# Placing the third maxima pairs of a slot by its local steps, in an attention kernel on eight cores

## The chip, the cores and the metric

The kernel runs on the 8 cores of one Trainium2 chip, four to a die. Every core runs the same program on its own share of the data, and no core waits for another. The metric is the device time of the slowest core in microseconds (us): the median of 3 runs is 858.9, and they lie between 858.85 and 859.25.

## The reference

The input x has 4096 tokens of 256 features. After a layer norm without gain, xn, the output is x + A(xn) + F(xn).

- A is full attention with 16 heads of 16 features: q, k and v from one masked weight, softmax(q k / 16) v over all 4096 keys, then a masked output weight and bias.
- F is two layers of local attention with 8 heads of 64 features: token shift, normed and rotated q and k, windows of 128 tokens that see themselves and the window before, an output product, then token shift, a layer norm, a hidden layer of 682 features gated by an exact gelu, and the product back to 256 features.

## The kernel before, in words

A core owns 512 tokens (its queries) and computes k and v of all 4096. After a first part that builds these come **five phases of 32 slots**. Phases 1 to 4 each run the softmax of one group of four heads: slot jt takes 128 keys, with four score products (`scores`, L766, heads 0 to 3), four exponentials on ScalarE (`exp`, L1126), and the value products of the slot two before (`values`, L778).

The exponential needs each row's maximum. Phase p (0 to 3) therefore also computes the maxima that phase p+1 subtracts. Their unit of work is the **maxima pair**: two products of 128x512 into a pair of PSUM banks (`max_scores`, L719, matmul L742) and one VectorE reduction over both (`max_reduced`, L1400, reduction L1404). A phase has 64 pairs, and `max_of_slots` says how many stand in each slot. In the middle phases 1 to 3 `spread_over(1, 28)` spreads them evenly over slots 1 to 27: two or three a slot, with a third pair in slots 3, 6, 9, 11, 14, 17, 19, 22, 25 and 27. Slots 28 to 31 hold none; in them the maxima are finished, negated and split, and stored as extra rows of the next phase's queries by a DMA from SP's queue (`load_max_rows`). In phases 1 and 2 SP first issues 32 loads of inputs for later maxima (`load_k_max`, L474, `load_q_max`, L481), the last 24 of which wait for the phase's last pair.

F is cut into **local steps** and these are laid over all slots (`places`): none or one in a slot, sometimes two. A step is written t.r, tile t and step r. What the kinds load:

- r = 0, 1, 3, 4: transposes and q, k, v products on TensorE, up to 2 us; r = 2 and 7 have no TensorE work; r = 7 has two elementwise passes on VectorE; r = 8 and 9 transpose q and k.
- units: one pair of heads of the local attention, on all engines.
- z, the steps after the units: z0 output product; z1 layer norm statistics, root and scaling on VectorE (`normed_stats`, `normed_root`, L1509 to L1531); z2 TensorE transposes the normed tile (`h_transposed`, L914); z3, z4 and z5 hidden layer, TensorE bound; z6 gelu on ScalarE; z7 and z8 gating on VectorE and the product back; at the end of z8 VectorE writes x, which the next tile's r = 3 needs.

Within a slot the order is written out by hand. TensorE: scores 0 and 1, local quarter 0, first pair, values, quarter 1, scores 2 and 3, second pair, quarter 2, third pair, quarter 3 (L1052 to L1069). VectorE: quarter 0, reduction, quarter 1, reduction, quarter 2, reduction, quarter 3. The first and second pair of a slot go to one pair of banks, and each waits until every earlier pair is reduced (L729). The third pair goes to the banks of the slot's scores and waits for the slot's four exponentials instead (L727); the next slot's scores then take the other banks (`swapped`) and wait for the second reduction (L762). In this document "3.19" is slot 19 of phase 3, and n is its number of pairs.

Of the kernel before, what the change touches and what calls it, by code (L numbers as in the profile page):

```python
# [35 lines left out]
NHG = H // HG  # L36
# [3 lines left out]
NK = N // P  # L40
# [9 lines left out]
MAXP = HG * QW * NC // 2  # L50
# [40 lines left out]
def modes(t):  # L91
    return TILES[t][1]
# [7 lines left out]
def attended(t):  # L100
    return [i for i in windows(t) if modes(t)[i] >= ATTN]


def fed(t):
    return modes(t)[1] == FULL


def short(t, i):
    return (TILES[t][0], TILES[t][2][i]) in SHORT


def units(t):

    return [(i, pairs) for i in attended(t)
            for pairs in ([range(PAIRS)] if short(t, i) else [range(p, p + 1) for p in range(PAIRS)])]
# [29 lines left out]
UNITS_AT, QUARTERS = 9, 4  # L145


def after_units(t):
    return UNITS_AT + len(units(t)) + 2
# [59 lines left out]
def steps_in_slot(s):  # L209
    return STEPS_AT[(NC - 1) * PLACES + s]  # L210
# [5 lines left out]
def spread_over(first, stop, total=MAXP):  # L216

    n = stop - first
    return [0] * first + [total * (k + 1) // n - total * k // n for k in range(n)] + [0] * (NK - stop)


def max_of_slots(phase):

    if phase == 0:
        return spread_over(0, 29, MAXP - EARLY)
    if phase == NHG:
        return [0] * NK
    return spread_over(1, 28)


NEGATED_AT, TRANSPOSED_AT, SPREAD_AT = 28, 29, 3
# [2 lines left out]
def max_parts(phase, jt):  # L234
    n = max_of_slots(phase)
    done = EARLY if phase == 0 else 0
    return list(range(done + sum(n[:jt]), done + sum(n[:jt + 1])))


def swapped(phase, jt):  # L240

    return 1 <= phase < NHG and sum(n == 3 for n in max_of_slots(phase)[:jt]) % 2 == 1


def slot_of_max(phase, i):
    n, jt = max_of_slots(phase), 0
    while i >= n[jt]:
        i, jt = i - n[jt], jt + 1
    return jt, i
# [1516 lines left out]
```

How the kernel before makes its waits and increments, by code:

```python
def after(eng, semaphore, count):  # L266
    if count > 0:
        eng.wait_ge(semaphore, count)
# [185 lines left out]
        @block.sync  # L455
# [42 lines left out]
                sp.dma_start(v_in[:, k % 2], v_tiles[:, hg, quarter * KQT * VT:(quarter + 1) * KQT * VT]).then_inc(d_v[k % 2], 16)  # L498
            def load_max_rows(hg):
                for part in range(3):
                    sp.dma_start(q_stage[KROWS + part:KROWS + part + 1, hg % 2].rearrange("o h (w p) -> o (h w) p", p=P),
                                 m_parts[:, part, :]).then_inc(d_q[hg % 2], 16)
            for c in range(NC):
                for s, (sc, q, t) in enumerate(SPLITS):
                    if sc == c:
                        sp.wait_ge(v_p3, s + 1)
                        dst = q_parts[:, P * t:P * t + P, :] if q else k_parts[:, P * t:P * t + P, c * CQ:(c + 1) * CQ]
                        sp.dma_start(dst.rearrange("t p n -> p t n"), parts[:, s % SPARE]).then_inc(d_parts[s % SPARE], 16)
                sp.wait_ge(a_vt, 2 * c + 2)
                sp.dma_start(v_tiles[:, :, c * QW * VT:(c + 1) * QW * VT], v_tmp[c % 2].rearrange("p g w n -> p g (w n)")).then_inc(d_vt[c % 2], 16)
                if c == NC // 2:
                    for b in range(SPARE):
                        sp.wait_ge(d_parts[b], 16 * stored(split_of[c, False, 0], b))
                    for hp in range(2):
                        load_k_max(0, hp, range(0, NC // 2), d_km_half[0])
                    load_q_max(0)
```

## Time and profile before

| | us |
|---|---|
| median of 3 runs | 858.9 |
| the profiled execution's own time | 864.09 |
| its span, on its slowest core, core 4 | 862.3 |
| spans of its eight cores | 850.9 to 862.3 |
| TensorE matmul busy on core 4 | 750.2 (87%) |
| VectorE busy | 510.1 (59%) |
| ScalarE busy | 480.1 (56%) |

The profile shows core 4. Busy shares are means over stages with different limits; what a slot costs is read from that slot. Here a slot is taken from its first score product to the next slot's, and the windows view gives each engine's busy time in it. A matmul's busy time includes its pipeline, so that a TensorE busy in the whole of a slot may still have room. The granted TensorE clock (PEclk) is 1.00 at 2.4 GHz and 0.50 at 1.2 GHz; a window that holds both shows the mean.

### The profile page before, as it was taken

How to read it: one execution, taken by the hardware profiler on the slowest of the kernel's cores; microseconds unless marked ns; L12 is line 12 of the kernel's file. 1: busy time of each engine (PE TensorE's matmuls, PEld its weight loads, DVE VectorE, ACT ScalarE, POOL GpSimd, SP SyncE). 2: the span in 40 equal slices, each digit the busy share in tenths (PEclk: the TensorE clock that was granted, in tenths of full speed). 3: DMA queues.
4: the chain of work that ended last, by engine and by line, in shares of the span. 5: the costliest groups of instructions: out<-in, count | busy, mean ns of one | idle time of the engine just before them, and what ended most of it. 6: DMA issues, size and time to landing. Idle time of an engine off the chain costs nothing.

```text
span 862.3 us, 10968 instructions; the slowest of 8 cores (850.9 to 862.3 us)
## 1 busy us (share of the span) xinstructions
PE 750.2 (87%) x3882; PEld 319.4 (37%) x3882; DVE 510.1 (59%) x846; ACT 480.1 (56%) x986; POOL 155.2 (18%) x172
## 2 busy tenths in 40 slices
PE   4897989796978888999879878889997989899987
PEld 2464545432444332334333223223333432333434
DVE  6675676768855648875454786657777553421201
ACT  1664543231445645776573565577764565889672
POOL 3112252023220023210002031231120002421000
PEclk9999877786699999999998999999999999999999
DMA  7769567200340020527513030663301020320000
GB/s 200 235 178 230 130 190 154 50 1 5 56 63 1 14 36 1 141 27 117 109 65 82 1 62 1 86 101 65 50 16 34 3 36 16 84 49 2 1 0 25
DMA packets 37085, 58.60 MB, mean 68 GB/s; under 512 B 6375, under 2 KB 25191, under 8 KB 35747
## 3 DMA queue, kind: packets, MB, share of 16 engines
q1 hardware_dynamic: 31798, 43.87, 25.3%
q0 software_dynamic: 2064, 10.88, 4.7%
q10 hardware_dynamic: 3168, 3.15, 1.5%
q8 instruction: 31, 0.51, 0.3%
q14 instruction: 24, 0.20, 0.1%
HBM read 46.03 MB, written 11.80 MB: 67 GB/s over the span
## 4 chain that ended last, share of the span: by engine, by line
PE 62%; DVE 16%; ACT 9%; issue 7%; POOL 2%; DMA 2%; SPq 2%; ACTq 0%; DVEq 0%; POOLq 0%
PE ps L778 12%; PE ps L766 10%; DVE maxima L1404 9%; PE ps L742 7%; PE ps L932 7%; PE ps L830 6%; ACT arena L1126 4%; PE ps L945 4%; PE ps L867 3%; PE ps L891 2%; PE ps L900 2%; PE ps L879 2%; DMA k_stage<-in_x 1%; PE ps L863 1%; PE ps L1007 1%
## 5 line engine op out<-in xcount | busy, mean ns | idle before, releaser
L1404 DVE TENSOR_REDUCE maxima<-ps 128x2 f32<-128x1024 f32 x256 | 310.6, 1223 | 153.1 <-PE ps L742 152.8
L1126 ACT ACTIVATE arena<-ps 128x512 f32<-128x512 f32 x512 | 276.5, 600 | 162.1 <-PE ps L766 160.6
L766 PE MATMUL ps<-q_stage,k_stage 99*128 99x512 bf16 x512 | 161.2, 391 | 22.1 <-ACT arena L1126 12.6
L742 PE MATMUL ps<-k_max,q_max 64*128 64x512 bf16 x512 | 105.5, 411 | 42.9 <-DVE maxima L1404 32.9
L778 PE MATMUL ps<-arena,v_stage 128*32 128x512 f32 x1024 | 139.0, 616 | 0.0
L766 PEld LDWEIGHTS ps<-q_stage,k_stage 99*128 99x128 bf16 x512 | 35.7, 98 | 172.5 <-ACT arena L1126 93.4
L830 PE MATMUL ps<-wqkv,xT 128*128 128x512 f32 x148 | 78.7, 659 | 9.2 <-ACT kT L1102 4.6
L742 PEld LDWEIGHTS ps<-k_max,q_max 64*128 64x128 bf16 x512 | 24.7, 94 | 137.6 <-DVE maxima L1404 88.2
L646 POOL TENSOR_TENSOR arena<-arena,tab 128x256 f32<-128x256 f32 x48 | 33.8, 732 | 212.0 <-issue 184.7
L680 POOL TENSOR_TENSOR e_sb<-e_sb,rsum 128x512 f32<-128x512 f32 x38 | 39.4, 1038 | 166.4 <-DVE rsum L1496 166.4
L932 PE MATMUL ps<-e_sb,w 128*128 128x256 f32 (+3 forms) x240 | 61.1, 399 | 2.0 <-ACT e_sb L1182 2.0
L932 PEld LDWEIGHTS ps<-e_sb,w 128*128 128x128 f32 (+1 forms) x240 | 43.1, 197 | 18.2 <-issue 6.9
L1000 PE MATMUL ps<-arena 128*128 128x512 f32 x72 | 38.0, 658 | 5.7 <-DVE k_stage L1382 3.0
L830 PEld LDWEIGHTS ps<-wqkv,xT 128*128 128x128 f32 x148 | 28.6, 205 | 37.9 <-issue 36.8
L1159 ACT ACTIVATE e_sb<-ps,nmax 128x256 f32<-128x256 f32 x76 | 35.4, 478 | 9.8 <-DVE nmax L1490 9.8
L1102 ACT ACTIVATE arena<-ps 128x1024 f32<-128x1024 f32 (+1 forms) x29 | 25.3, 879 | 22.4 <-PE ps L715 14.8
L632 POOL TENSOR_TENSOR arena<-arena,rn 128x512 f32<-128x512 f32 x13 | 14.0, 1075 | 127.3 <-DVE rn L1352 109.2
L1490 DVE TENSOR_REDUCE nmax<-ps 128x2 f32<-128x512 f32 x38 | 26.0, 685 | 14.8 <-PE ps L867 14.8
L778 PEld LDWEIGHTS ps<-arena,v_stage 128*32 128x32 f32 x1024 | 20.3, 109 | 37.4 <-issue 25.2
L1007 PE MATMUL ps<-arena 128*128 128x256 f32 x128 | 33.7, 411 | 0.2 <-ACT v_in L1102 0.2
L945 PE MATMUL ps<-w,arena 128*128 128x256 f32 (+3 forms) x120 | 33.4, 412 | 0.0
L652 POOL TENSOR_TENSOR arena<-arena,tab 128x512 f32<-128x512 f32 x24 | 31.8, 1344 | 1.9 <-PE ps L945 1.9
(149 smaller groups left out, 748.2 us busy)
## 6 DMA issues: line engine op xcount, KB each, us to landing
k_stage<-k_parts SPq DMA_DIRECT2D x96, 128.0 KB, 5.7
k_parts<-k_stage SPq DMA_DIRECT2D x16, 384.0 KB, 5.3
k_max<-k_parts SPq DMA_DIRECT2D x48, 128.0 KB, 5.9
v_in<-v_tiles SPq DMA_DIRECT2D x16, 256.0 KB, 6.1
k_stage<-in_x ACTq DMA_DIRECT2D x6, 512.0 KB, 6.5
wqkv<-in_wqkv POOLq DMA_DIRECT2D x2, 1536.0 KB, 12.5
w<-in_w POOLq DMA_DIRECT2D x2, 1364.0 KB, 11.7
v_tiles<-v_in SPq DMA_DIRECT2D x4, 512.0 KB, 6.0
```

Source lines behind the costliest of these rows:

```text
L680: g.tensor_tensor(e_sb[:, u % 2], e_sb[:, u % 2], rsum[:, u % 2].unsqueeze(2).to_broadcast([P, 2, ST]), ALU.mult).then_inc(g_en, 1)
L742: ins = mm(ps[:, bank + rg, :], q_max[r, hg % 2, hp, w * P:w * P + P], k_max[r, hp, ch * CQ:ch * CQ + CQ], start=True, stop=True)
L766: mm(ps[:, score_bank(hg, jt, h), :], k_stage[0:KALL, k % RING, h, at:at + P], q_stage[0:KALL, hg % 2, h, :], start=True, stop=True).then_ ...
L778: ins = mm(ps[VE * h:VE * h + VE, ACC, :], v_stage[:, k % 2, jt % KQT, VE * h:VE * h + VE], probs[:, e % PROBS, :], start=(jt == 0), stop= ...
L830: ins = mm(ps[:, F0 + b, :], (xT0, xT1)[kk][:, i * P:i * P + P], wqkv[:, kk, b * INNER:(b + 1) * INNER], start=(kk == 0), stop=(kk == 1))
L932: ins = mm(ps[0:k, F0 + (2 * p + j) % 3, (m % 2) * ST + lo:(m % 2) * ST + ST], w1[:, kk, at:at + k], hT[:, kk, lo:], start=(kk == 0), stop ...
L945: ins = mm(ps[lo:P, F2, w * D:w * D + D], uT[0:k, m, w * P + lo:w * P + P], w2[0:k, m, :], start=(m == 0), stop=(m == MT - 1))
L1000: ins = mm(ps[:, split_bank(s), :], wT[:, kk, at:at + P], xnT[:, c % 2, kk, :], start=(kk == 0), stop=(kk == 1))
L1007: ins = mm(ps[:, V_BANK, (w % 2) * D:(w % 2) * D + D], xnT[:, c % 2, kk, w * P:w * P + P], wT[:, kk, 2 * D:3 * D], start=(kk == 0), stop=( ...
L1126: nc.scalar.activation(probs[:, e % PROBS, :], ps[:, score_bank(hg, jt, h), :], ACT.Exp).then_inc(a_exp, 1)
L1159: ins = nc.scalar.activation(e_sb[:, u % 2, j, :], ps[:, F0 + j, 0:ST], ACT.Exp, bias=nmax[:, u % 2, j:j + 1], accum_out=esum[:, u % 2, j: ...
L1404: v.tensor_reduce(maxima[:].rearrange("p (r x) c -> p r x c", r=2)[:, :, hp * QW + w, ch:ch + 1], ps[:, bank:bank + 2, :], AX.X, ALU.max). ...
```

## The change

The slots of the third pairs in phases 1 to 3 are now chosen by the local steps there. A slot beside z1 or z2 (a layer norm) has one pair; all others from 1 to 27 have two; and the pairs that are left are spread over the slots that `roomy` accepts: r = 0, 1, 3, 4, the steps with a unit's exponentials (r = 10 to 17), and z0, z3, z4, z5, z7 and z8. Phase 1 begins in slot 0. Each phase keeps its 64 pairs. A third pair comes to 1.2, 1.4, 1.7, 1.8, 1.18, 1.20, 1.23, 1.24, to 2.1, 2.2, 2.5, 2.8, 2.10, 2.24, 2.26, and to 3.4, 3.5, 3.8, 3.12, 3.16, 3.20, 3.23, 3.26. It leaves 1.3, 1.6, 1.9, 1.14, 1.17, 1.19, 1.22, 1.25, then 2.3, 2.11, 2.14, 2.17, 2.19, 2.25, 2.27, and 3.3, 3.6, 3.14, 3.17, 3.25. The layer norms: 1.0 and 1.1 go from 0 and 2 pairs to 1 and 1, 3.18 and 3.19 from 2 and 3 to 1 and 1. (The layer norm between phases 1 and 2 lies in slots without pairs.) Of the slots that lose a third pair, 2.3, 2.11, 2.19, 2.27, 3.3, 3.14 and 3.17 have no local step.

```diff
+def roomy(t, r):
+
+    k, z = r - UNITS_AT, r - after_units(t)
+    return r in (0, 1, 3, 4) or 0 <= k - 1 < len(units(t)) or (fed(t) and z in (0, 3, 4, 5, 7, 8))
+
+
+def maxima_by_work(phase):
+
+    first = 0 if phase == 1 else 1
+    here = [steps_in_slot(phase * NK + jt) for jt in range(NK)]
+    n = [2 if first <= jt < 28 else 0 for jt in range(NK)]
+    for jt in range(first, 28):
+        if any(fed(t) and r - after_units(t) in (1, 2) for t, r in here[jt]):
+            n[jt] = 1
+    room = [jt for jt in range(1, 28) if n[jt] == 2 and any(roomy(t, r) for t, r in here[jt])]
+    more = MAXP - sum(n)
+    for k in range(more):
+        n[room[(2 * k + 1) * len(room) // (2 * more)]] += 1
+    assert sum(n) == MAXP and max(n) == 3 and n.count(3) % 2 == 0
+    return n
+
+
+MAX_OF_SLOTS = {phase: maxima_by_work(phase) for phase in range(1, NHG)}
+
+
 def max_of_slots(phase):
 
     if phase == 0:
         return spread_over(0, 29, MAXP - EARLY)
     if phase == NHG:
         return [0] * NK
-    return spread_over(1, 28)
+    return MAX_OF_SLOTS[phase]
```

## Rows read from the trace of the kernel before

**Rows 1.** The cores view: span and mean granted clock of three cores.
```profile
core 0: 857.0 us, clock 0.952
core 4: 862.3 us, clock 0.932
core 6: 850.9 us, clock 0.962
```
**Rows 2.** The page's costliest groups: busy us, mean ns, idle before and releaser.
```profile
L1404 DVE TENSOR_REDUCE maxima<-ps 128x2 f32<-128x1024 f32 x256 | 310.6, 1223 | 153.1 <-PE ps L742 152.8
...
L742 PEld LDWEIGHTS ps<-k_max,q_max 64*128 64x128 bf16 x512 | 24.7, 94 | 137.6 <-DVE maxima L1404 88.2
```
**Rows 3.** Windows, core 4: slots without local step, 3.21 (n=2), 2.11 (n=3). Columns first.
```profile
core 4: us, PE busy (x) PEld busy (x) DVE busy (x) ACT busy (x) POOL busy (x), PEclk, DMA share, GB/s
674.01:676.94 2.93, 2.78 (x18) 0.65 (x16) 1.33 (x2) 2.47 (x6) 0.00 (x0) 1.00 0.02 6
484.89:489.00 4.11, 3.17 (x20) 0.67 (x18) 2.52 (x3) 2.17 (x4) 0.00 (x0) 1.00 0.00 0
```
**Rows 4.** Windows, core 4: 2.2 (z4, n=2), 1.3 (z4, n=3), units 1.23 (n=2), 1.25 (n=3).
```profile
427.17:433.43 6.26, 6.26 (x33) 3.62 (x32) 2.79 (x3) 3.73 (x8) 0.00 (x0) 1.00 0.00 0
271.68:278.36 6.68, 6.68 (x35) 3.62 (x34) 2.45 (x2) 3.95 (x9) 0.00 (x0) 1.00 0.01 2
377.52:382.34 4.82, 4.82 (x37) 1.83 (x35) 4.07 (x6) 3.78 (x10) 1.04 (x1) 1.00 0.18 28
387.15:392.19 5.04, 5.04 (x39) 1.94 (x37) 3.34 (x5) 3.77 (x10) 1.04 (x1) 1.00 0.84 175
```
**Rows 5.** Windows, core 4: layer norm slots 3.18, 3.19, and 1.0 with 1.1.
```profile
654.59:658.39 3.80, 3.65 (x21) 1.34 (x21) 3.04 (x6) 1.74 (x4) 0.00 (x0) 1.00 0.00 0
658.39:666.05 7.66, 4.00 (x22) 1.17 (x23) 6.82 (x21) 3.30 (x7) 0.00 (x0) 1.00 0.00 0
255.60:263.47 7.87, 4.62 (x21) 2.11 (x21) 5.43 (x21) 4.33 (x8) 0.00 (x0) 0.99 0.11 33
```
**Rows 6.** Timeline of 3.19, core 4: start, us, engine, line, operation, [idle before, releaser].
```profile
662.40 0.41 DVE L1531 TENSOR_SCALAR hn<-ps,mv,rstd 128x128 f32<-128x128 f32 x1
...
664.34 0.39 PE L742 MATMUL ps<-k_max,q_max 64*128 64x512 bf16 x2 [2.27 <-DVE maxima L1404]
...
664.66 0.65 PE L914 MATMUL ps<-mats,hn 128*128 128x128 f32 x4
```
**Rows 7.** Windows, core 4: gelu and after, 3.25 with 3.26 (n=3, 2), 2.5 (n=2), 2.6 (n=3).
```profile
693.46:709.27 15.81, 13.23 (x59) 5.30 (x59) 10.11 (x16) 8.99 (x14) 0.00 (x0) 1.00 0.11 20
...
444.16:451.00 6.84, 3.42 (x22) 1.00 (x21) 4.12 (x8) 6.68 (x11) 0.53 (x1) 1.00 0.45 171
451.00:460.52 9.52, 9.52 (x34) 3.61 (x35) 4.67 (x6) 2.65 (x5) 0.00 (x0) 0.82 0.07 26
```
**Rows 8.** Windows, core 4: z8 in 1.8 (n=2) and 3.27 (n=3); 1.9 with 1.10.
```profile
305.00:310.92 5.92, 5.77 (x30) 2.69 (x29) 1.34 (x2) 2.66 (x5) 3.36 (x5) 1.00 0.40 60
709.27:716.36 7.09, 6.16 (x31) 2.78 (x31) 2.51 (x3) 3.83 (x6) 4.53 (x6) 1.00 0.00 1
310.92:322.87 11.95, 9.93 (x43) 2.67 (x43) 7.75 (x8) 5.75 (x11) 1.86 (x2) 1.00 0.00 0
```
**Rows 9.** Windows, core 4: 1.14 with 1.15 (r = 7), 2.17 to 2.20, 2.24 to 2.27.
```profile
337.17:346.20 9.03, 6.09 (x37) 1.33 (x35) 8.05 (x7) 4.14 (x9) 6.61 (x8) 1.00 0.00 0
509.91:527.94 18.03, 15.64 (x137) 5.40 (x137) 13.97 (x14) 11.71 (x24) 1.03 (x1) 1.00 0.29 44
542.63:562.16 19.53, 17.34 (x80) 4.83 (x80) 13.38 (x13) 11.35 (x20) 5.22 (x6) 1.00 0.70 94
```
**Rows 10.** Timeline of SP's issues, core 4: before phase 1, and at phase 2's end.
```profile
215.41 33.03 SPq L474 DMA_DIRECT2D k_max<-k_parts  x16
...
561.90 4.44 SPq L474 DMA_DIRECT2D k_max<-k_parts  x8
...
573.82 1.78 SPq L502 DMA_DIRECT2D q_stage<-m_parts  x3
```
**Rows 11.** Windows, core 4: 40 us of the part before the phases.
```profile
165.00:205.00 40.00, 35.10 (x124) 15.34 (x123) 29.61 (x43) 12.31 (x21) 5.71 (x7) 0.81 0.00 1
```

## The prediction

> **What bounds the kernel now.** The cores view comes first: the spans lie within 1.3% of each other [rows 1], so one core stands for all, and the step to 858.9 is made at the end. The page's groups come next: a reduction takes 1.22 us, VectorE waits 153 us for maxima products, and TensorE's loads for these products wait 88 us for reductions [rows 2]. Two engines hand one pair of banks back and forth, and neither is full over the span. So the question is asked slot by slot, in the windows view.
>
> There a third pair has two prices. In a slot without local step it makes 2.93 us into 4.11, 1.18 us, which is one reduction, while TensorE is busy for 3.17 [rows 3]. In a hidden layer slot it makes 6.26 into 6.68, and beside a unit 4.82 into 5.04 [rows 4]: 0.42 and 0.22 us, TensorE's own time, with the reduction under local work. The evenly spread third pairs pay both prices, wherever they fall. The dearest place is the layer norm: 3.18 and 3.19 take 11.46 us with TensorE busy for 7.65 [rows 5]. The timeline shows why: the normed tile is ready at 662.8, but TensorE transposes it at 664.66, as the slot's second pair stands ahead of the transposes and waits for a reduction that VectorE makes after the norm [rows 6].
>
> **The change, part by part.** Every phase keeps 64 pairs; products and reductions stay the same, and only waits can go. A price taken from two rows of the same local step is called matched; what a neighbouring slot gives or takes is said.
>
> Layer norm 3.18 and 3.19, five pairs to two. One reduction stands ahead of the statistics instead of two around them, so the norm ends some 7.1 us after 3.18 begins (8.2 now); nothing is ahead of the transposes (0.65 us): together 7.8 us. **-3.7.** What is late next is VectorE's norm itself; with no gain from the earlier norm it would be -1.9.
>
> Layer norm 1.0 and 1.1: there the norm was not delayed; now one reduction stands ahead of the statistics (+1.2 us on the norm) and the second pair goes from ahead of the transposes. These cancel: 7.87 us [rows 5] becomes 8.0. **+0.1**, bounds -0.5 and +1.3. The inputs of that earlier pair are issued from 215 us on, 40 us ahead [rows 10].
>
> Gelu and after (z6, then z7): 15.81 us with three pairs and then two. With two and three it is what 2.5 and 2.6 show: 6.84, and 9.52 under a clock of 0.82, TensorE busy throughout, hence 9.52 x 0.82 = 7.8 at full clock, taken as 8.0 [rows 7]. Two such places, 1.6 and 3.25, gain 1.0 each. 2.5 itself gets a third pair: 7.26 + 8.55 + 0.42 against 14.85, +1.4. **-0.6**, bounds +1.4 and -1.0.
>
> The seven slots without local step: at 1.18 each [rows 3] they would give 8.3. But a third pair is the last thing of its slot, and an empty slot behind a slot that now has one waits for that reduction before its first pair: 1.9 with 1.10, a loaded slot with three and an empty one with two, takes 11.95 us [rows 8], and its empty part 3.79 instead of 2.93. So 2.19, 3.3 and 3.14 count in full, 3.6 together; 2.3, 2.11, 2.27 and 3.17, whose slot before gets a third, count 0.3 to 0.65, 2.1 together. **-5.7**, bounds -3.0 and -8.3.
>
> r = 7 (1.14, 2.14): VectorE is busy for 8.05 of 9.03 us in 1.14 and 1.15 [rows 9], and a reduction less is 1.0 to 1.2 of them. **-2.0.**
>
> r = 9 (1.17, 2.17): the third pair delays the unit's maximum behind it; 1.1 each out of the 18.03 us of 2.17 to 2.20 [rows 9]. **-2.2.** The pair that leaves 1.9 for 1.8: in 3.27 a third pair beside z8 costs 7.09 - 5.92 = 1.17 [rows 8], yet 1.9 waits for z8's result anyway, and 1.9 and 1.10 then have no backlog: **-1.2** net. 2.25 has a third pair before it in 2.24, so only **-0.5** of the 19.53 us of 2.24 to 2.27 [rows 9].
>
> Other slots that lose one: one hidden layer slot and four unit slots, 0.42 + 4 x 0.22. **-1.3.**
>
> The slots that gain one, apart from 1.7, 1.8, 2.5 and 3.26 above: six hidden layer slots 6 x 0.42 = 2.5, with three empty slots behind them that wait 0.35 each, 1.05; six full units 6 x 0.22 = 1.3; 1.18 and 3.4, beside a first unit where less TensorE work covers it, 0.5 each; 2.8, 2.10, 2.24, 2.26 and 3.16, 1.6 together by the prices above. **+7.4**; the empty slots 1.21 (later) and 1.26 and 3.7 (earlier) change it by -0.3.
>
> No DMA moves, but SP waits for pairs: at phase 2's end 24 loads go out from 561.9 on and the rows of the maxima from 573.8 to 575.6 [rows 10], before phase 3 can start. The last pair stays in slot 27, as far from the slot's end within some 0.3 us. **+0.2.** The added wait, a third pair's for the fourth exponential, has quarter 3 of TensorE and the next slot's scores behind it; the matched rows contain it.
>
> Sum: -3.7 + 0.1 - 0.6 - 5.7 - 2.0 - 2.2 - 1.2 - 0.5 - 1.3 + 7.4 - 0.3 + 0.2 = **-9.8 us**. Against the profiled execution's 864.1 this is 854.3. That execution is above the median because core 4 ran part of the time before the phases at a granted clock of 0.81 [rows 11], where the change does nothing; the slots of the middle phases are what the sum uses. So it goes off the median as it stands: 858.9 - 9.8 = 849.1, said as **849.0**.
>
> **The rivals.** *Little of it comes.* If the empty slots give back only half (2.9), because third pairs at the end of loaded slots are reduced in them, 2.5 costs its 1.4 and 1.6 and 3.25 give 1.0 together, and 1.9 and 2.25 give nothing: -3.7 + 0.1 + 0.4 - 2.9 - 2.0 - 2.2 - 1.3 + 7.3 = -4.3, **854.6**. For it: 1.10's 3.79 us. Against: half of the empty slots have no new third pair before them. 0.13.
>
> *Slower: the third pair stops TensorE in the loaded slots.* It stands between quarters 2 and 3 and waits for the slot's last exponential, which ScalarE makes after the local step's own work; what is queued behind, half of a product and the next scores, is then late. The 23 added pairs cost 7.4 and what stands beside z7 and z8, some 0.35 each; what is removed gives about 17. From 17/23 = 0.74 us a pair the change loses. At z8's 1.17 [rows 8] it would be 23 x 1.17 - 17 = +10, **869**. For it: that row. Against: the hidden layer and unit rows, which are most of the 23 [rows 4]. 0.05.
>
> *The clock rises less often or falls more.* Stalls bring the clock down: in 2.6, behind a slot in which TensorE was busy for half of the time, it is at 1.2 GHz for part of the slot, and this costs 9.52 - 7.8 = 1.7 us [rows 7]. If the filled stalls of 3.19, 1.14 or 3.3 save one or two of these on the slowest core: 849 - 1.7 to 3.4, **845.6 to 847.3**. 0.08. None is in the forecast, since the gelu's stall stays and the slowest of eight cores counts.
>
> *Denser products, lower clock throughout.* Core 4 had 0.81 in every part of 40 us, busy for 35.1 [rows 11]: 35.1 x 0.19 = 6.7 us lost. Were the middle phases to draw this for some 58 us, the gain would be gone: **858.9**, and no faster. Against: no stretch of the middle phases holds it in this trace (2.2 and 1.3, with no gap in TensorE's work, are at 1.00 [rows 4]), and the change adds no product. 0.04. The Trainium skill, "TensorE: Matmul & The Clock Gate", section "Seeing it yourself", says that a current limit takes a whole die to 13/16 of the clock once three of its cores run dense matmuls, which speaks against packing them. The trace agrees on the figure, 0.81, but not on the whole die: core 6, of core 4's die, has the highest mean clock of these rows [rows 1].
>
> **How the numbers follow.** Forecast 0.70, the four rivals 0.13, 0.05, 0.08 and 0.04. A measurement of this kernel can tell 0.2%, 1.7 us, from no change. Faster takes the forecast, the first and the third rival, 0.91; no change the fourth, 0.04; slower the second, 0.05. The range reaches down to 844, two low-clock stretches less and the empty slots at their upper bound in part, and up to 855, the first rival; 0.09 lies in the cases above it, the rest in the tails.
>
> **What would show it.** After: 3.18 with 3.19 near 7.8 us and the transposes right behind the norm; slots without local step near 2.9 to 3.8 us and none at 4.1; hidden layer slots with three pairs 0.4 longer and unit slots 0.2; 1.0 with 1.1 still near 8; VectorE's idle before reductions down. Wrong would be: 1.17 or so in many loaded slots, empty slots that stay near 4, phase 3 starting no earlier within its last slots' chain, or a middle phase with a clock of 0.81.

## The result, and the profile after

The changed kernel takes **850.07 us** (median of 6 runs, 848.26 to 851.81); the kernel before took 859.08 in the same comparison. The ratio is **0.9896**, with a 95% interval of 0.9876 to 0.9917: 8.9 us faster. In some executions several cores run at a lower clock (0.92 to 0.93 instead of 0.96, in norm_only) and take longer; ratios leave these out, so the experiments below are told in ratios. The profiled execution took 848.26 us. Three of its cores in the cores view:

```profile
core 2: 843.0 us, clock 0.961
core 4: 846.4 us, clock 0.957
core 5: 846.5 us, clock 0.957
```

No core shows the 0.81 of [rows 11] any more, and the clocks are as far apart as 0.957 and 0.961. The page, on core 5, has in its costliest groups (the changed kernel's lines stand 25 further down: L742 is L767, L1404 is L1429):

```profile
L1429 DVE TENSOR_REDUCE maxima<-ps 128x2 f32<-128x1024 f32 x256 | 311.2, 1222 | 142.2 <-PE ps L767 141.4
...
L767 PEld LDWEIGHTS ps<-k_max,q_max 64*128 64x128 bf16 x512 | 24.7, 94 | 130.5 <-DVE maxima L1429 86.9
```

Against [rows 2], which are of core 4, VectorE waits 11.4 us less for maxima products (141.4 against 152.8); the work is the same. Where this shows is read slot by slot in the windows view of core 5: 1.2, 1.8, 1.9 with 1.10, 1.14 with 1.15, then 2.3, 2.5, 2.6, 2.19, and 3.18 to 3.21.

```profile
core 5: us, PE busy (x) PEld busy (x) DVE busy (x) ACT busy (x) POOL busy (x), PEclk, DMA share, GB/s
253.53:262.99 9.46, 9.20 (x35) 4.68 (x34) 2.62 (x3) 4.13 (x9) 0.00 (x0) 0.73 0.00 0
294.65:301.74 7.09, 6.16 (x32) 2.78 (x31) 2.51 (x3) 3.83 (x6) 4.53 (x6) 1.00 0.33 51
301.74:311.24 9.50, 9.27 (x41) 2.59 (x41) 6.49 (x7) 4.69 (x10) 0.68 (x1) 1.00 0.00 0
325.54:333.55 8.01, 5.87 (x34) 1.30 (x33) 7.02 (x6) 4.24 (x9) 6.61 (x8) 1.00 0.00 0
421.31:425.10 3.79, 2.85 (x18) 0.58 (x17) 2.89 (x4) 2.25 (x6) 0.00 (x0) 1.00 0.00 0
431.99:439.69 7.70, 3.78 (x23) 1.09 (x22) 3.12 (x5) 7.11 (x11) 0.53 (x1) 0.99 0.50 181
439.69:450.87 11.18, 10.82 (x36) 4.06 (x35) 6.81 (x10) 2.17 (x4) 0.00 (x0) 0.70 0.01 1
505.36:508.90 3.54, 3.03 (x17) 0.66 (x17) 2.75 (x4) 2.17 (x5) 0.78 (x1) 1.00 0.00 0
639.45:643.52 4.07, 3.50 (x21) 1.24 (x19) 3.19 (x6) 2.16 (x5) 0.00 (x0) 1.00 0.00 0
643.52:647.48 3.96, 3.13 (x19) 1.04 (x19) 3.58 (x18) 2.60 (x5) 0.00 (x0) 1.00 0.00 0
647.48:655.10 7.62, 6.94 (x36) 3.53 (x33) 3.37 (x3) 4.13 (x9) 0.00 (x0) 1.00 0.00 1
655.10:658.89 3.79, 2.85 (x18) 0.57 (x16) 2.56 (x3) 2.25 (x6) 0.00 (x0) 1.00 0.01 4
```

Four things are to be seen. The layer norm, 3.18 with 3.19, takes 8.03 us instead of 11.46 [rows 5]. The loaded slot 1.8 pays 1.17 for its third pair and 1.9 with 1.10 give 2.45 back [rows 8]. The slot without local step 3.21 went from 2.93 [rows 3] to 3.79, though its own two pairs did not change. And 2.5 with 2.6 take 18.88 us instead of 16.36 [rows 7], at a clock of 0.70 in 2.6.

The timeline of core 5 shows the second half of this. First the way from the norm to the hidden layer in 3.19 and 3.20 (L1556 the norm, L939 the transposes, L1207 ScalarE's scaled copy, L957 the hidden layer), then 3.20's third pair, its reduction, and 3.21's first pair:

```profile
646.53 0.40 DVE L1556 TENSOR_SCALAR hn<-ps,mv,rstd 128x128 f32<-128x128 f32 x1
...
646.99 0.66 PE L939 MATMUL ps<-mats,hn 128*128 128x128 f32 x4 [0.74 <-DVE hn L1556]
...
647.68 1.02 ACT L1207 ACTIVATE e_sb<-ps,ln_gb 128x256 f32<-128x256 f32 x2 [0.52 <-PE ps L939]
...
648.75 1.99 PE L957 MATMUL ps<-e_sb,w 128*128 128x256 f32 x8 [0.68 <-ACT e_sb L1207]
...
654.78 0.39 PE L767 MATMUL ps<-k_max,q_max 64*128 64x512 bf16 x2
...
655.21 1.23 DVE L1429 TENSOR_REDUCE maxima<-ps 128x2 f32<-128x1024 f32 x1 [1.02 <-PE ps L767]
...
656.50 0.39 PE L767 MATMUL ps<-k_max,q_max 64*128 64x512 bf16 x2 [0.79 <-DVE maxima L1429]
```

The transposes now follow the norm within 0.1 us of its end. But the hidden layer then waits 0.68 us for ScalarE's copy, which earlier lay under 3.19's remaining work. In 3.21 the first pair waits 0.79 us for a reduction that belongs to the slot before.

One more reading is needed, since the cores differ. For each slot take the shortest of its eight lengths: on cores where nothing disturbs a slot, it repeats within 0.02 us. The sums, in us:

| phase | shortest, before | after | mean core, before | after |
|---|---|---|---|---|
| 1 | 160.9 | 159.3 | 163.9 | 159.5 |
| 2 | 157.1 | 157.6 | 158.7 | 158.0 |
| 3 | 154.1 | 151.7 | 157.1 | 153.0 |
| sum | 472.0 | 468.5 (-3.5) | 479.6 | 470.4 (-9.2) |

The shortest slots are 3.5 us apart. The other 5.7 is what slots cost beyond their shortest, and 5.25 of it stands in slots that ran at 1.2 GHz for a part on some cores before (1.1, 1.2, 1.7, 1.9, 1.14 to 1.16, 2.5, 2.6, 2.9, 3.20, 3.26); 3.3 with 3.4 and 2.31 give 1.25, and 3.28 with 3.29, slower after on four cores, take 0.75 back.

This is not yet the split between order of work and clock. 1.2 and 2.6 ran at 1.2 GHz for a part on all eight cores in both kernels, so their shortest lengths hold it too, and 2.6 had more of it after: 6.5 us a core against 4.1. The clock changes in the traces, added up, make 22.2 us a core at 1.2 GHz in phases 1 to 3 before and 16.2 after, 6.0 less. In the windows of before_fill below, a slot at the lower clock is longer by about its length times (1 - PEclk): 1.65, 1.46 and 1.68 us measured, 1.67, 1.74 and 1.68 by this product. Time at 1.2 GHz, a PEclk of 0.50, then costs half of itself, and 6.0 us less of it are worth 3.0. So by estimate some 3.0 of the 9.2 us are the clock's, and some 6.2 are waits that the order of work took away. Whole executions agree: span times (1 - granted clock) is 37.3 us a core in the mean of the 45 executions of the kernel before that the experiments' ratios use, and 34.4 in the 6 of the changed kernel.

### The profile page after: what moved, and what is told of

The parts are those of the page before. It is cut to its first block, busy times and chain, and to the rows that moved or that the text cites. A ratio compares the mean times of both kernels' runs of the same rounds, so it can differ in the third digit from the quotient of the medians.

```text
span 846.5 us, 10967 instructions; the slowest of 8 cores (843.0 to 846.5 us)
## 1 busy us (share of the span) xinstructions
PE 736.0 (87%) x3882; PEld 311.7 (37%) x3882; DVE 510.7 (60%) x846; ACT 479.1 (57%) x986; POOL 155.3 (18%) x172
## 3 DMA queue, kind: packets, MB, share of 16 engines
q10 hardware_dynamic: 3168, 3.15, 1.5%
## 4 chain that ended last, share of the span: by engine, by line
PE 62%; DVE 17%; ACT 10%; issue 7%; POOL 2%; DMA 1%; SPq 0%; ACTq 0%; DVEq 0%; POOLq 0%
PE ps L803 13%; PE ps L791 11%; DVE maxima L1429 9%; PE ps L767 7%; PE ps L957 7%; PE ps L855 6%; ACT arena L1151 5%; PE ps L970 4%; PE ps L925 2%; PE ps L892 2%; PE ps L916 2%; DMA k_stage<-in_x 1%; PE ps L904 1%; PE ps L1032 1%; PE ps L888 1%
## 5 line engine op out<-in xcount | busy, mean ns | idle before, releaser
L1429 DVE TENSOR_REDUCE maxima<-ps 128x2 f32<-128x1024 f32 x256 | 311.2, 1222 | 142.2 <-PE ps L767 141.4
L791 PE MATMUL ps<-q_stage,k_stage 99*128 99x512 bf16 x512 | 163.0, 392 | 19.1 <-ACT arena L1151 12.2
L767 PE MATMUL ps<-k_max,q_max 64*128 64x512 bf16 x512 | 102.7, 400 | 38.5 <-DVE maxima L1429 31.5
L855 PE MATMUL ps<-wqkv,xT 128*128 128x512 f32 x148 | 72.9, 617 | 7.9 <-ACT kT L1127 4.6
L767 PEld LDWEIGHTS ps<-k_max,q_max 64*128 64x128 bf16 x512 | 24.7, 94 | 130.5 <-DVE maxima L1429 86.9
L957 PE MATMUL ps<-e_sb,w 128*128 128x256 f32 (+3 forms) x240 | 59.1, 388 | 2.7 <-ACT e_sb L1207 2.7
L957 PEld LDWEIGHTS ps<-e_sb,w 128*128 128x128 f32 (+1 forms) x240 | 41.0, 187 | 18.4 <-issue 6.6
L855 PEld LDWEIGHTS ps<-wqkv,xT 128*128 128x128 f32 x148 | 26.9, 193 | 34.1 <-issue 33.2
L1127 ACT ACTIVATE arena<-ps 128x1024 f32<-128x1024 f32 (+1 forms) x29 | 25.3, 880 | 21.0 <-PE ps L740 11.7
L1032 PE MATMUL ps<-arena 128*128 128x256 f32 x128 | 34.4, 417 | 0.2 <-ACT v_in L1127 0.2
L1032 PEld LDWEIGHTS ps<-arena 128*128 128x128 f32 x128 | 26.9, 213 | 13.2 <-issue 6.8
```

The lines of the kernel that those rows point to most:

```text
L767: ins = mm(ps[:, bank + rg, :], q_max[r, hg % 2, hp, w * P:w * P + P], k_max[r, hp, ch * CQ:ch * CQ + CQ], start=True, stop=True)
L791: mm(ps[:, score_bank(hg, jt, h), :], k_stage[0:KALL, k % RING, h, at:at + P], q_stage[0:KALL, hg % 2, h, :], start=True, stop=True).then_ ...
L855: ins = mm(ps[:, F0 + b, :], (xT0, xT1)[kk][:, i * P:i * P + P], wqkv[:, kk, b * INNER:(b + 1) * INNER], start=(kk == 0), stop=(kk == 1))
L957: ins = mm(ps[0:k, F0 + (2 * p + j) % 3, (m % 2) * ST + lo:(m % 2) * ST + ST], w1[:, kk, at:at + k], hT[:, kk, lo:], start=(kk == 0), stop ...
L1032: ins = mm(ps[:, V_BANK, (w % 2) * D:(w % 2) * D + D], xnT[:, c % 2, kk, w * P:w * P + P], wT[:, kk, 2 * D:3 * D], start=(kk == 0), stop=( ...
L1429: v.tensor_reduce(maxima[:].rearrange("p (r x) c -> p r x c", r=2)[:, :, hp * QW + w, ch:ch + 1], ps[:, bank:bank + 2, :], AX.X, ALU.max). ...
```

## The experiments

Ten kernels, each as a ratio to the kernel before on the same chip; us is (ratio - 1) x 859. The slot sums are of phases 1 to 3, as above, and the last column is the mean of eight cores.

| kernel | ratio, interval | us | shortest | mean | us at 1.2 GHz |
|---|---|---|---|---|---|
| before | 1 | 0 | 472.0 | 479.6 | 22.2 |
| changed | 0.9896, 0.9876 to 0.9917 | -8.9 | 468.5 | 470.4 | 16.2 |
| p1_only | 0.9948, 0.9931 to 0.9964 | -4.5 | 470.7 | 475.0 | 17.5 |
| p2_only | 0.9997, 0.9987 to 1.0007 | -0.3 | 474.4 | 479.7 | 25.6 |
| p3_only | 0.9970, 0.9945 to 0.9994 | -2.6 | 470.9 | 476.2 | 19.6 |
| filler | 0.9980, 0.9969 to 0.9991 | -1.7 | 473.5 | 477.4 | 20.1 |
| norm_only | 0.9968, 0.9947 to 0.9990 | -2.7 | 470.6 | 475.0 | 17.9 |
| followed | 0.9865, 0.9841 to 0.9889 | -11.6 | 463.6 | 466.9 | 15.8 |
| followed_fill | 0.9825, 0.9802 to 0.9849 | -15.0 | 459.9 | 463.2 | 6.0 |
| after_fill | 0.9887, 0.9850 to 0.9925 | -9.7 | 464.4 | 468.9 | 9.4 |
| before_fill | 0.9940, 0.9921 to 0.9958 | -5.2 | 469.6 | 473.3 | 8.1 |
| followed_fill2 | 0.9815, 0.9794 to 0.9835 | -15.9 | 460.0 | 463.3 | 5.5 |

**One phase at a time: p1_only, p2_only, p3_only.** The new placement holds in one phase, the even spread in the other two:

```diff
-MAX_OF_SLOTS = {phase: maxima_by_work(phase) for phase in range(1, NHG)}
+MAX_OF_SLOTS = {phase: maxima_by_work(phase) if phase == 1 else spread_over(1, 28) for phase in range(1, NHG)}
```

> The new placement in phase 1 alone, phases 2 and 3 spread evenly as before. By the prediction's own terms phase 1 gives -3.0 us, all of it in slots at full clock. The rival reading of the two traces: the slots on undisturbed cores give only -1.6 us in phase 1, and the rest comes from stretches at half clock that no longer happen behind 1.9 and 1.14 (10.6 us a core at half clock in phase 1 before, 6.8 after), another -1.9. So both expect some -3 to -3.5 us in the total, but the first expects the slots' shortest lengths to carry it, the second expects them to carry half, with no half clock in 1.9 and 1.14 on any core.

> The new placement in phase 2 alone. The prediction's terms give -1.8 us for phase 2. The undisturbed slots of the two traces give +0.6 (what 2.11, 2.19, 2.27 and the like give back is paid again by empty slots behind loaded slots with three pairs and by 2.5 and 2.6), and the half clock at 2.9 that goes is worth -0.8 on the mean core. So the first theory expects -1.8 us (ratio 0.998), the second no change within 0.5 us.

> The new placement in phase 3 alone, which holds the layer norm 3.18 and 3.19. The prediction's terms give -5.1 us, all in slots at full clock. The undisturbed slots of the two traces give -2.4, and the half clock that goes behind 3.3, in 3.20 and in 3.26 is worth some -2 on the mean core. So the first expects -5.1, the second -4 to -4.5, with 3.20 at full clock on every core.

Phase 1 alone gives 4.5 us, 1.5 of it in its own shortest slots and 4.4 on its mean core: 1.9 stands at 6.57 and 1.14 at 3.79 us on all eight cores at the full clock. The time at 1.2 GHz in this phase fell from 10.7 to 6.8 us a core, so by the price above some 2 of the 4.4 are the clock's. Phase 2 alone gives nothing that can be measured (0.1 us in its shortest slots). Phase 3 alone gives 2.6 us, 2.4 in its shortest slots. Its 3.20 was to run at the full clock everywhere and did not: it took 7.62 us on five cores and 9.3 on cores 2, 5 and 7, at a clock near 0.82. So an emptied stall makes the half clock rarer, and not impossible. The three parts add up to 7.4 us, which the interval of the whole allows.

**Work that nobody needs: filler.** Before's placement; 16 score products are made again in front of stalls, which adds 3.5 us of TensorE work.

```diff
+REPEATS = {(3, 19, 3): 6, (1, 14, 1): 2, (1, 9, 1): 4, (2, 9, 1): 4}
...
-                mm(ps[:, score_bank(hg, jt, h), :], k_stage[0:KALL, k % RING, h, at:at + P], q_stage[0:KALL, hg % 2, h, :],
-                   start=True, stop=True).then_inc(t_s, 1)
+                for again in range(REPEATS.get((hg + 1, jt, h), 0) + 1):
+                    ins = mm(ps[:, score_bank(hg, jt, h), :], k_stage[0:KALL, k % RING, h, at:at + P], q_stage[0:KALL, hg % 2, h, :],
+                             start=True, stop=True)
+                ins.then_inc(t_s, 1)
```

> The kernel before with nothing moved, and 16 score products made again into the same bank in places where TensorE waits anyway: six in 3.19, four each in 1.9 and 2.9, two in 1.14. If the clock falls because of the stalls and these falls cost time, TensorE does 3.5 us more work and yet the half clock goes from 1.9, 2.9 and 3.20 on every core (3.20 then 6.30 us on all cores instead of 6.30 to 7.99; 1.9 and 2.9 some 8.2 to 8.4 instead of 8.16 to 9.86), and the total falls by 1.5 to 3 us. If stalls matter only by their own length, every slot keeps its length or grows by up to 0.2 us for each repeated product that does not fit, and the total is the same or up to 3 us longer.

1.7 us less, with more work. 1.9 and 2.9 stand at 8.16 on all cores at the full clock, where they were up to 9.8; 1.15 went to the half clock on all cores instead (3.94 to 4.82 us on the mean core), and 2.12 on four. 3.20 was to be at 6.30 on all cores as well, and was on five; it took 7.96 to 7.99 on cores 2, 5 and 7.

**The layer norm alone: norm_only.** Before's spread, the two layer norms with one pair a slot, the three freed third pairs in 3.5, 3.8 and 3.12.

```diff
+MAX_OF_SLOTS = {
+    1: maxima_by_list(0, (3, 6, 9, 11, 14, 17, 19, 22, 25, 27), (0, 1)),
+    2: maxima_by_list(1, (3, 6, 9, 11, 14, 17, 19, 22, 25, 27), ()),
+    3: maxima_by_list(1, (3, 5, 6, 8, 9, 11, 12, 14, 17, 22, 25, 27), (18, 19)),
+}
```

(`maxima_by_list` takes the first slot, the slots with three pairs and those with one; the others up to 27 have two.)

> Before's even spread, with the layer norm part alone: 1.0 and 1.1 hold one pair each, 3.18 and 3.19 one each, and the third pairs of phase 3 stand in 3, 5, 6, 8, 9, 11, 12, 14, 17, 22, 25, 27. Theory (the forecast's own term): 3.18 with 3.19 at 8.0 us instead of 11.45, 3.20 back at 6.3 to 6.9 with its two pairs and at the full clock, three third pairs moved to units at 0.2 to 0.5 each, 1.0 with 1.1 +0.3: 1.5 to 2.5 us less in the shortest slots, and the time 1.5 to 4 us under before. Rival (3.20 pays it back, since TensorE now reaches the hidden layer's first step before ScalarE has prepared its operand): 3.20 stands above 7.0 us with two pairs as well, and the time is under 1.5 us better.

2.7 us less. The windows of 3.19 and 3.20 on core 5:

```profile
core 5: us, PE busy (x) PEld busy (x) DVE busy (x) ACT busy (x) POOL busy (x), PEclk, DMA share, GB/s
649.65:653.63 3.98, 3.13 (x19) 1.04 (x20) 3.60 (x18) 2.60 (x5) 0.00 (x0) 1.00 0.00 0
653.63:660.83 7.20, 6.52 (x34) 3.53 (x32) 3.37 (x3) 3.92 (x8) 0.00 (x0) 1.00 0.01 3
```

3.20 has two pairs, as before, the full clock, and takes 7.2 us where before's shortest was 6.30: the rival of this run holds as to the slot (above 7.0); as to the time the interval, 0.9 to 4.6 us, leaves both open. The layer norm's 3.4 us come with 0.9 behind them, 0.68 of it the wait for ScalarE's copy that the timeline of the changed kernel shows.

**Third pairs only in front of loaded slots: followed.** The layer norm part stays; the third pairs stand beside local steps whose next slot has a local step too, as far as there are such.

```diff
+    1: maxima_by_list(0, (3, 7, 8, 11, 18, 19, 22, 23, 24, 27), (0, 1)),
+    2: maxima_by_list(1, (1, 4, 6, 8, 9, 18, 20, 21, 22, 27), ()),
+    3: maxima_by_list(1, (4, 5, 6, 8, 9, 11, 12, 13, 15, 22, 26, 27), (18, 19)),
```

> The layer norm part as in the changed kernel; third pairs only beside local steps that are followed by a slot with a local step, as far as there are such: phase 1 in 3, 7, 8, 11, 18, 19, 22, 23, 24, 27, phase 2 in 1, 4, 6, 8, 9, 18, 20, 21, 22, 27, phase 3 in 4, 5, 6, 8, 9, 11, 12, 13, 15, 22, 26, 27. Theory (the forecast's mis-sized step is the empty slot behind a loaded slot with three pairs, 0.86 us where 0.35 was taken, together with z6 and 3.20): the empty slots 1.5, 2.3, 2.11, 2.25, 3.17, 3.21, 3.24 go from 3.79 to 2.9, 2.5 with 2.6 goes back to 16.4 or less, 3.20 to 6.3 to 7.2; phases 1 to 3 are 13 us shorter than before in the shortest slots (the changed kernel: 3.5), and the time is 840 to 846. Rival (a third pair costs its place about the same wherever it stands, and what the empty slots get back appears in the loaded ones): the shortest slots stay within 2 us of the changed kernel's, and the time at 848 to 851.

11.6 us less, some 847.5 us: between the theory's 840 to 846 and the rival's 848 to 851, and the interval touches both. The slots tell them apart. Windows on core 0: 1.2, 2.3, 2.6, 2.20, 3.13, 3.15.

```profile
core 0: us, PE busy (x) PEld busy (x) DVE busy (x) ACT busy (x) POOL busy (x), PEclk, DMA share, GB/s
252.45:261.68 9.23, 8.97 (x33) 4.69 (x32) 2.96 (x4) 3.92 (x8) 0.00 (x0) 0.70 0.00 0
418.77:421.70 2.93, 2.79 (x17) 0.64 (x16) 1.32 (x2) 2.46 (x6) 0.00 (x0) 1.00 0.00 0
435.43:444.94 9.51, 9.51 (x34) 3.61 (x35) 4.67 (x6) 2.60 (x5) 0.00 (x0) 0.82 0.01 2
504.50:510.01 5.51, 4.77 (x54) 2.24 (x55) 4.32 (x4) 3.09 (x6) 0.00 (x0) 1.00 0.00 0
617.03:621.92 4.89, 4.25 (x32) 1.51 (x30) 4.14 (x6) 3.78 (x10) 1.04 (x1) 1.00 0.00 0
625.23:630.27 5.04, 4.30 (x30) 1.64 (x31) 3.85 (x4) 3.08 (x6) 0.00 (x0) 1.00 0.17 24
```

The seven empty slots did what the theory says: 2.3 is back at 2.93, and so are 1.5, 2.11, 2.25, 3.17, 3.21 and 3.24 (2.92 to 2.96): the empty slot's 0.86 us is the price of the slot in front of it. The shortest slots are 8.4 us under before, not 13, above all because a third pair beside 2.20, 3.13 and 3.15 cost a whole reduction, 1.03 to 1.15 us, and 2.18, 2.4 and 2.22 lost 0.5 to 1.0. What these six wait for was not taken apart.

**The half clock: before_fill, followed_fill, followed_fill2, after_fill.** Products are made again in front of the stalls that bring 1.2 GHz: scores as in filler, and in 2.5 the second pair.

```diff
+REPEATS = {(1, 1, 1): 8, (2, 10): 10, (1, 9, 1): 4, (1, 14, 1): 2, (2, 9, 1): 4, (3, 19, 3): 6}   # before_fill
+REPEATS = {(1, 1, 1): 8, (2, 11): 5}                               # followed_fill, after_fill
+REPEATS = {(1, 1, 1): 8, (2, 11): 10, (3, 19, 3): 3, (3, 20, 1): 3}   # followed_fill2
...
-                for rg in range(2):
+                for rg in list(range(2)) * (REPEATS.get((hg, i), 0) + 1):
```

> The kernel before, its placement untouched, with repeated products at six stalls: score products of head 1 nine times in 1.1, five times in 1.9 and 2.9, three times in 1.14, of head 3 seven times in 3.19, and the second pair of 2.5 eleven times, 8.4 us more TensorE work at the full clock. Theory (the half clock behind a stall follows from the stall, and costs more than the work that prevents it): 1.2 and 2.6 go to the full clock, 7 and 8.2 us, 1.9 and 2.9 stand at 8.16 on all cores, and the time is 3 to 6 us under before though no placement changed. Rival (the clock is worth little, and the 5.7 us of the changed kernel's gain that its shortest slots do not show come from elsewhere): no change, or up to 4 us above before.

5.2 us less than before, with more work and no pair moved: 24 score products and 10 pairs are repeated, and each repeat starts 0.216 us after the one before it, 7.3 us together. One core of each, windows of 1.9, 2.6 and 3.20; the kernel before, core 2:

```profile
core 2: us, PE busy (x) PEld busy (x) DVE busy (x) ACT busy (x) POOL busy (x), PEclk, DMA share, GB/s
300.69:310.50 9.81, 8.73 (x27) 2.41 (x27) 5.20 (x5) 4.01 (x7) 1.86 (x2) 0.83 0.00 0
442.45:452.12 9.67, 9.57 (x34) 3.61 (x35) 4.67 (x6) 2.71 (x5) 0.00 (x0) 0.82 0.01 2
657.47:665.45 7.98, 7.98 (x32) 4.63 (x33) 3.52 (x3) 3.32 (x7) 0.00 (x0) 0.79 0.00 1
```

before_fill, core 2:

```profile
core 2: us, PE busy (x) PEld busy (x) DVE busy (x) ACT busy (x) POOL busy (x), PEclk, DMA share, GB/s
300.85:309.01 8.16, 7.94 (x30) 2.41 (x30) 5.20 (x5) 4.06 (x7) 1.87 (x2) 1.00 0.00 0
442.11:450.32 8.21, 8.11 (x35) 3.54 (x35) 5.97 (x10) 2.60 (x5) 0.00 (x0) 1.00 0.00 1
657.74:664.04 6.30, 6.30 (x32) 3.54 (x33) 3.52 (x3) 3.33 (x7) 0.00 (x0) 1.00 0.01 4
```

The same slots with the same pairs are 1.65, 1.46 and 1.68 us shorter once PEclk is 1.00. 2.6 reads 8.2 on all eight cores; 1.2 reads 7.21 on five and 8.8 on three, and 3.20 reads 6.30 on six and 7.96 on two. The time at 1.2 GHz is 14.1 us a core less than before, worth 7.0 by the price above; the mean core's phases are 6.3 shorter.

> As followed, with TensorE's two stalls that bring 1.2 GHz on all eight cores filled by repeated products: the score product of head 1 in 1.1 is made nine times instead of once, and the second pair of 2.5 six times, 3.3 us more TensorE work. Theory (the half clock behind a stall follows from the stall): 1.2 and 2.6 run at the full clock on all cores, 1.2 at about 6.9 instead of 8.2 or more, 2.6 at about 8.5 instead of 9.5 or more, and the time is 0.5 to 3.5 us under followed. Rival (the half clock comes at a set place or from the long work before it): 1.2 and 2.6 stay at the half clock for part of their time, and the time is 0 to 3 us above followed, by the added work.

> As followed_fill, with the second pair of 2.5 made eleven times instead of six, and the score products of head 3 in 3.19 and of head 1 in 3.20 four times each. Theory (2.5 held its stall in part, so five cores still had the half clock in 2.6): 2.6 at 8.2 and 3.20 at 7.2 on all eight cores, and the time 0.979 to 0.982 of before. Rival (the longer chain of repeated products only delays the reduction and the third steps behind it): 2.5 or 2.6 is 1 us longer on all cores and the time 0.983 or more of before.

> The changed kernel with the same repeated products in 1.1 and 2.5. Theory (half clock behind a stall): 1.2 goes from 9.3 to about 7.3 and 2.6 from 11.0 to 8.5 to 9, both at the full clock, and the time is 1 to 4 us under the changed kernel's 850, so 846 to 849. Rival: both stay at the half clock in part, and the time is 850 to 853.

followed_fill is at 0.9825, 3.4 us under followed, though their intervals touch. Its core 0, windows of 1.2 and 2.6:

```profile
core 0: us, PE busy (x) PEld busy (x) DVE busy (x) ACT busy (x) POOL busy (x), PEclk, DMA share, GB/s
255.60:262.81 7.21, 6.53 (x34) 3.54 (x32) 3.37 (x4) 3.92 (x8) 0.00 (x0) 1.00 0.01 2
436.56:444.76 8.20, 8.10 (x34) 3.53 (x35) 5.05 (x8) 2.59 (x5) 0.00 (x0) 1.00 0.00 0
```

1.2 has the full clock on all eight cores; 2.6 has it on three, and 9.75 us on the others. The longer filling of followed_fill2 brings 2.6 to 8.28 and 3.20 to 7.21 on all eight, as its theory had it, but 1.2, filled as before, fell on three cores, and 0.9815 cannot be told from 0.9825. after_fill could not be told from the changed kernel: its 1.2 is at the full clock on three cores (7.62) and its 2.6 on one (9.07, and 10.3 to 11.7 on the others). So filling a stall makes the half clock rarer; what decides on which core it still comes is open. Of all kernels run here, followed_fill and followed_fill2 are the fastest, some 844 and 843 us, and faster than both kernels of this case.

## Why the prediction was right in its number and not in its sum

The forecast was 849.0, the result is 850.1, and the range held it. But the sum behind it, -9.8 us of waits with the clock at nothing, came out as some -6.2 of waits and -3.0 of clock, by the estimate above. That the number held is luck: a miss of 3.6 us in the waits and one of 3.0 in the clock offset each other. The terms against the shortest slots:

| term | forecast | measured |
|---|---|---|
| layer norm 3.18, 3.19 | -3.7 | -3.4 |
| layer norm 1.0, 1.1 | +0.1 | +0.3 |
| gelu, three places | -0.6 | -0.05: -1.15, -1.15, +2.25 |
| 2.19, 3.3, 3.14 | -3.6 | -3.7 |
| 2.3, 2.11, 2.27, 3.17 | -2.1 | -1.2 |
| r = 7 | -2.0 | -2.1 |
| r = 9, with 1.18 | -1.7 | -1.65 |
| 1.8, 1.9, 1.10 | -1.2 | -1.3 |
| 2.25 and the other losers | -1.8 | -1.2 |
| six hidden layer slots | +2.5 | +3.9 |
| three empty slots behind them | +1.05 | +2.6 |
| units and 3.4 | +1.8 | +2.15 |
| 2.8 with 2.9, 2.10, 2.24, 2.26, 3.16 | +1.6 | +1.9 |
| 1.21, 1.26, 3.7; phase 2's end and the rest | -0.1 | +0.35 |

**What held.** The layer norm, the three empty slots that count in full, r = 7, r = 9 and the backlog of 1.9: -12.2 forecast together, -12.15 measured. They were read from the timeline of the norm, from slots without local step with two and three pairs, and from windows of the slots themselves. That 1.8's third pair costs 1.17 and 1.9 gives it back was read from [rows 8] and came out to a tenth.

**What was mis-sized.** First, the empty slot behind a loaded slot with three pairs: the text had 1.10's 3.79 instead of 2.93 in hand, 0.86 us, and took 0.35. Behind hidden layer slots it is 0.86 every time (1.5, 3.21, 3.24), and 2.3, 2.11, 2.27 and 3.17 gave 0.31 each, the low end of the 0.3 to 0.65 that the sum took at 0.52, since they stayed at 3.79. This is 2.4 us of the 6.3 that the shortest slots miss, and followed shows it by taking the third pair in front away. Second, 3.20: what is late next was named as VectorE's norm itself, and it is the way through the transposes and ScalarE's copy (0.68 us idle); with two pairs 3.20 costs 0.9 more, with three 1.3. Third, the clock where it is at 1.2 GHz on all cores. 2.5 with 2.6 cost 2.25 instead of 1.4, and 2.08 on the mean core; there they have 2.6 us more at 1.2 GHz than before, worth 1.3, and without it they cost 0.8. 1.2 reads 1.07 more, but that is not the price of its pair: before's shortest, 8.21, is core 4, which had 3.3 us at 1.2 GHz there where the others had 4.3 to 5.5, and on the mean core 1.2 grew by 0.54. At the full clock 1.2 is 7.21 with two pairs (before_fill) and 7.62 with three (after_fill), the 0.4 that was forecast.

**What was valued at nothing.** The third rival, the clock, had 0.08, "since the gelu's stall stays and the slowest of eight cores counts". The gelu's stall stayed, and 2.6 and 1.2 are at the half clock in part on all cores in both kernels. But 1.9, 2.9, 3.20 and 3.26, which were so on three to five cores each, and 1.14 or 1.15, on four, are at the full clock on all cores after. Every core had had some of them, so the slowest core gained as the others did. That the clock follows the filled stall, and not the placement as such, is shown by before_fill; how much of the 8.9 us is its part is only estimated (3.0 us on the mean core, from one profiled execution of each kernel).

The first rival, 854.6 with half of the empty slots' gain, is nearer to what the order of work did than the forecast is: its -4.3 us lies between the -3.5 of the shortest slots and the -6.2 of the estimate. The second decides at 0.74 us a pair; the 18 added pairs of the four rows of losses cost 10.5 us, 0.58 each with the empty slots behind them, so it was nearer than its 0.05 said: in phase 2 alone losses and gains cancel. The fourth needed 0.81 in a middle phase: the changed kernel shows only 0.50 and 1.00 on all eight cores. The Trainium skill, "TensorE: Matmul & The Clock Gate", section "Seeing it yourself", speaks for that rival with its limit of 13/16 under dense matmuls on three cores of a die, and the profiled run of the changed kernel does not bear it out. The Trainium skill, "TensorE: Matmul & The Clock Gate", section "HAM oscillation — how this bites in real kernels", describes a loop whose TensorE falls to the low clock in each wait for a DMA and starts slow behind it; before_fill agrees in that filled waits gave 5.2 us, though the waits here are for other engines.

## What to carry to other kernels

Read the price of moved work from the slot behind it as well: a last step that ends its slot is paid by whoever comes first in the next one, and a row that shows this price (here 0.86 us) is to be taken whole. Before a stall is valued by its own length, see in the windows whether the stretch behind it is at the half clock on some cores; that made some 3 of the 9 us here, and repeated products in the stalls of a kernel that was otherwise unchanged gave 5.2 us. The shortest of eight lengths is a slot's price at the full clock only where some core had the full clock in it. A third pair beside a local step cost 0.2 to 0.4 us in many slots whose next slot has a local step too, and about a whole reduction in others (1.8, 2.8, 2.20, 3.13, 3.15), so cheap slots run out.

## What the runs showed of the hardware

A kernel became faster by work that it throws away: 7.3 us of repeated products in before_fill took 5.2 us off.

3.3 differs from core to core without any change of clock. In the timeline of the kernel before, VectorE's copy of the values, L1430, beside GpSimd's addition, L676, on core 0 and on core 3:

```profile
580.86 1.27 POOL L676 TENSOR_TENSOR residual_in<-residual_in,last_bias 128x512 f32<-128x512 f32 x1 [5.74 <-DMA residual_in<-in_x]
581.20 1.22 DVE L1430 COPY v_stage<-v_in 128x512 f32<-128x512 f32 x1
...
580.93 0.42 DVE L1430 COPY v_stage<-v_in 128x512 f32<-128x512 f32 x1
581.83 1.26 POOL L676 TENSOR_TENSOR residual_in<-residual_in,last_bias 128x512 f32<-128x512 f32 x1 [6.80 <-DMA residual_in<-in_x]
```

The copy takes 0.42 us alone and 1.22 when GpSimd's addition has begun before it. The Trainium skill, "SBUF — State Buffer", section "SBUF: two separate sides", says that VectorE and GpSimd contend for one pair of ports, and that whoever starts first holds it for its whole instruction. These four rows agree with it. The addition starts when a transfer lands, and so it meets the copy on some cores and not on others: in the kernel before it began first on cores 0, 1, 5, 6 and 7, where the copy takes 0.76 to 1.48 us, ends 0.29 us after the addition each time, and 3.3 takes 4.56 to 5.27, against 0.42 and 4.2 on the other three.

On the same five cores the next slot, 3.4, is then at 1.2 GHz for a part and takes 5.75 to 5.81 us instead of 4.26. Windows of 3.4, core 0:

```profile
585.32:591.08 5.76, 5.23 (x23) 1.14 (x23) 3.53 (x4) 3.08 (x8) 1.04 (x1) 0.70 0.00 0
```

The same on core 3:

```profile
584.26:588.52 4.26, 3.73 (x22) 0.98 (x23) 3.21 (x4) 3.08 (x8) 1.04 (x1) 1.00 0.00 0
```

That the longer stall in 3.3 brings the lower clock in 3.4 fits all eight cores of this run, but it is not the whole rule: in the changed kernel 3.3 is longer on cores 0, 1 and 4, and 3.4 is at 1.2 GHz on core 0 alone.
